# Six bodies for the steps of a pipelined gated-delta-rule and expert kernel, and its four engine orders written anew

## The chip, the cores and the metric

The kernel runs on all 8 cores of one Trainium2 chip. Each core computes one of the 8 batch rows of 256 tokens; nothing is exchanged between cores, but every core also normalizes and routes the tokens of the others, since the experts' gating needs to know which experts are active at all. The metric is the device time in microseconds (us) of the slowest core, as the median of the runs of one kernel.

## What is computed

The reference, cut to what matters:

```python
xn = layernorm(x)                                   # x: (8, 256, 256)
# attention branch: 16 key heads, 32 value heads, head size 128
qkv, z = xn @ W_qkv.T, xn @ W_z.T
q, k, v = split(silu(causal_conv4(qkv, conv_w)))
q, k = l2norm(q), l2norm(k)
beta, decay = sigmoid(xn @ W_b.T), exp(-exp(A_log) * softplus(xn @ W_a.T + dt_bias))
def step(state, (q, k, v, b, d)):
    state = state * d
    delta = (v - k @ state) * b
    state = state + outer(k, delta)
    return state, q @ state
y = rms_norm(scan(step) * silu(z)) * norm_w
s = y @ W_out.T
# expert branch: top 2 of 8
probs = softmax(gelu(xn @ rw1) @ rw2)
for e in range(8):
    Ye = gelu(xn @ w1[e] + b1[e]) @ w2[e] + b2[e]
    Ce = gelu(b1[e]) @ w2[e] + b2[e]
    # for each of the two choices k: weight * (Ye where e was chosen, else Ce), if any token chose e
out = x + s * silu(expert_sum)
```

## The kernel before, in words

The scan over tokens is replaced by the solution of a triangular system per head and half: the 256 tokens are two chunks of 128. For each key head (`x.j`, 0 to 15) the kernel projects q, k, v and z, convolves, forms the similarities, the matrices M and A of the two chunks (`matrix_MA`, tile M_A), inverts a unit triangular matrix in seven doubling levels (`level_start`, `level`, with `mask` on VectorE and `grow` on ScalarE between them), solves and corrects for both chunks (`solve`, `residual`, `correct`, `cross`), and forms the outputs (`outputs`, `gated`, `y_square`, `rms`, `out`, `add`). Every f32 operand is split into a high and a low f16 part, so each product is three f16 matmuls; the high parts of the weights come from DRAM by a casting DMA that GpSimd issues (`cast_head` into w_hi, `cast_expert` into expert_hi), the low parts are subtractions on GpSimd (`head_lo`, `expert_lo`). The first head and first expert unit are cast by ScalarE instead (`early_head`, also for head 1, and `early_expert`).

The work is a software pipeline of 18 steps (`STEPS = NJ + LAG`). In step s, `at_lag(0, ...)` handles head s (projection up to the similarities), `at_lag(1, ...)` head s - 1 (M_A and the inversion), `at_lag(2, ...)` head s - 2 (solve and output). Beside them stand half an expert's hidden layer (`hidden(s, i)`, four pieces in each step), an expert's second product in odd steps (`product`), its bias-only output in even steps (`bias_only`), and in even steps 2 to 14 the normalization and router of another core's tokens (`pair_stats`, `pair_normed`, `pair_transposes`, `pair_hi`, `pair_lo`, `pair_router`, `pair_hidden`, `pair_logits`). The routing proper is in steps 1 and 15 (`route`, `route_part`).

Every engine runs its own queue in order, and what stands where is written out by hand: the blocks of GpSimd, ScalarE, VectorE and TensorE each have an `even_step` and an `odd_step`, a plain list of stages, and `drive` calls the one or the other for each s (line 396). SyncE has one body for all steps and loads the raw weights, the rows of decays and the other cores' tokens. Stages wait for each other by semaphores; a stage whose operand is not there stops everything behind it on its engine.

Ahead of step 0 stands a prologue: layer norm, transposes, the projection of a and b, the router of the core's own tokens (`router_hidden(0)` on ScalarE, `logits_copy(0)` on VectorE, `router(0)` and `logits(0)` on TensorE), and the first part of the decays (`decays_a`). In step 0 follow `gelu_b1` (the Gelu of the experts' biases), `decays_b` and `decays_c`, whose rows SyncE stores to DRAM and reads back broadcast to all partitions (`load_rows`), for `decays` (E_incl) and GpSimd's `E_strict`.

Waits that the prediction speaks of: `head_lo(h, 0)` waits for the raw weights and for the cast DMA of head h (`s_wld`, `s_whd`); `add` waits for `s_yr`, which `rms` gives; `rms` waits for `y_mean`; `matrix_MA` waits for the similarities, `E_strict` and beta; `out(x, 1)` waits for `add(x, 0)`; and SyncE's `load_expert(u)` waits until `expert_lo(u - 2, 3)` is done:

```python
                elif part == 0:
                    pool.wait_ge(s_wld[h % HRAW], 16 * (h // HRAW + 1))
                    pool.wait_ge(s_whd[h % HRING], 16 * cast_number(h, HRING, EARLY_HEADS))
```

## Time and profile before

| | us |
|---|---|
| median of 3 runs | 453.54 |
| lowest and highest run | 452.56, 463.56 |
| the profiled execution | 453.29 |
| its span, slowest core (0) | 451.1 |
| span of the other cores | 447.7 to 450.4 |

The profile is of core 0 of that one execution, and the times in it count from the first instruction of that core. The difference between the execution's time and its span, 2.2 us, lies around the program. The page gives TensorE 383.8 us of busy time, VectorE 363.5, ScalarE 350.8 and GpSimd 314.5; these are sums over stages with different limits, so the prediction reads them stretch by stretch. DVE is VectorE, ACT is ScalarE, POOL is GpSimd, PE is TensorE and SP is SyncE; PEld is TensorE's weight load.

### The profile page before, as it was taken

How to read it: one execution, taken by the hardware profiler on the slowest of the kernel's cores; microseconds unless marked ns; L12 is line 12 of the kernel's file. 1: busy time of each engine (PE TensorE's matmuls, PEld its weight loads, DVE VectorE, ACT ScalarE, POOL GpSimd, SP SyncE). 2: the span in 40 equal slices, each digit the busy share in tenths (PEclk: the TensorE clock that was granted, in tenths of full speed). 3: DMA queues.
4: the chain of work that ended last, by engine and by line, in shares of the span. 5: the costliest groups of instructions: out<-in, count | busy, mean ns of one | idle time of the engine just before them, and what ended most of it. 6: DMA issues, size and time to landing. Idle time of an engine off the chain costs nothing. (4 is left out here: it accounts for less than half of the span.)

```text
span 451.1 us, 11879 instructions; the slowest of 8 cores (447.7 to 451.1 us)
## 1 busy us (share of the span) xinstructions
PE 383.8 (85%) x4122; PEld 327.1 (72%) x4122; DVE 363.5 (81%) x859; ACT 350.8 (78%) x752; POOL 314.5 (70%) x297
## 2 busy tenths in 40 slices
PE   0627788999889998999889998999899988997995
PEld 0424567797778976798769877897679877885773
DVE  3378979987997789888998799788989799997533
ACT  2787869688996979687978889687968898886730
POOL 3349867977787778796897778787888769547200
PEclk9967969999999999999999999999999999999995
DMA  7939959862699329863997249832975271000000
GB/s 171 234 48 263 229 101 175 231 144 48 106 213 245 71 40 198 175 175 50 142 278 166 46 92 244 213 63 49 208 234 121 49 186 39 2 3 1 1 2 23
DMA packets 19035, 57.30 MB, mean 127 GB/s; under 512 B 2264, under 2 KB 6816, under 8 KB 16928
## 3 DMA queue, kind: packets, MB, share of 16 engines
q1 hardware_dynamic: 14800, 43.16, 35.7%
q0 software_dynamic: 4176, 13.37, 20.1%
q8 instruction: 34, 0.56, 0.5%
q14 instruction: 25, 0.20, 0.2%
HBM read 69.58 MB, written 0.31 MB: 155 GB/s over the span
## 5 line engine op out<-in xcount | busy, mean ns | idle before, releaser
L1156 DVE TENSOR_TENSOR neg_P<-inv_B,level_masks 128x512 f16<-128x512 f32 (+1 forms) x112 | 72.4, 647 | 18.2 <-PE inv_B L1521 10.4
L510 POOL TENSOR_TENSOR expert_lo<-expert_raw,expert_hi 128x512 f16<-128x512 f32 x64 | 75.9, 1207 | 1.0 <-ACT expert_hi L650 1.0
L769 ACT CAST BT_XT<-inv_BT_XT 128x384 f16<-128x384 f32 x160 | 69.4, 493 | 6.8 <-PE inv_BT_XT L1547 6.3
L497 POOL TENSOR_TENSOR w_lo<-w_raw,w_hi 128x512 f16<-128x512 f32 x48 | 54.6, 1160 | 14.9 <-ACT w_hi L643 14.7
L571 POOL TENSOR_TENSOR y_rms<-y_mean_sq_eps,minus_half 128x4 f32<-128x4 f32 x16 | 24.1, 1509 | 50.1 <-DVE y_mean_sq_eps L1185 50.1
L1625 PE MATMUL z_out_ps<-w_out_scaled,yT 128*128 128x256 f32 x128 | 35.6, 403 | 8.2 <-DVE attn_sum L1198 7.7
L1086 DVE SCALAR_TENSOR_TENSOR conv<-qk_ps,conv_w,conv 128x255 f32<-128x255 f32 (+2 forms) x96 | 41.6, 475 | 1.2 <-ACT conv L715 0.8
L1086 DVE SCALAR_TENSOR_TENSOR conv<-v_ps,conv_w,conv 128x255 f32<-128x255 f32 (+2 forms) x96 | 41.6, 475 | 0.9
L1058 DVE TENSOR_TENSOR hidden_lo<-hidden,hidden_hi 128x256 f16<-128x256 f32 x64 | 38.6, 604 | 2.9 <-ACT hidden_hi L697 2.9
L552 POOL TENSOR_TENSOR M_lo<-M_A,M_hi 128x512 f16<-128x512 f32 x16 | 23.0, 1438 | 25.4 <-ACT M_hi L758 25.4
L1538 PE MATMUL inv_B<-neg_P,BT_XT 128*128 128x128 f16 (+1 forms) x320 | 30.8, 215 | 9.2 <-DVE neg_P L1156 6.8
L1423 PE MATMUL expert_ps<-expert_hi,hidden_hi 128*128 128x256 f16 x128 | 34.9, 273 | 0.0
L1423 PE MATMUL expert_ps<-expert_hi,hidden_lo 128*128 128x256 f16 x128 | 34.9, 273 | 0.0
L1423 PE MATMUL expert_ps<-expert_lo,hidden_hi 128*128 128x256 f16 x128 | 34.9, 273 | 0.0
L1198 DVE SCALAR_TENSOR_TENSOR attn_sum<-z_out_ps,y_rms,attn_sum 128x256 f32<-128x256 f32 x62 | 26.9, 475 | 9.2 <-PE z_out_ps L1625 8.7
L694 ACT ACTIVATE hidden<-expert_ps,b 128x256 f32<-128x256 f32 x64 | 30.5, 476 | 2.5 <-PE expert_ps L1405 1.4
L1538 PEld LDWEIGHTS inv_B<-neg_P,BT_XT 128*128 128x128 f16 x320 | 20.6, 98 | 15.6 <-DVE neg_P L1156 13.4
L1547 PE MATMUL inv_BT_XT<-BT_XT,neg_P 128*128 128x192 f16 x256 | 31.6, 246 | 0.0
L1625 PEld LDWEIGHTS z_out_ps<-w_out_scaled,yT 128*128 128x128 f32 x128 | 22.8, 198 | 11.9 <-issue 9.7
L1405 PE MATMUL expert_ps<-xT_hi,expert_hi 128*128 128x256 f16 x128 | 24.3, 271 | 6.9 <-ACT hidden L694 5.2
L697 ACT CAST hidden_hi<-hidden 128x256 f16<-128x256 f32 x64 | 25.9, 405 | 5.1
L1129 DVE SCALAR_TENSOR_TENSOR M_A<-qk_ps,beta_scaled,E_incl_strict 128x256 f32<-128x256 f32 x64 | 26.5, 476 | 2.3 <-POOL E_incl_strict L532 1.4
(290 smaller groups left out, 1351.0 us busy)
## 6 DMA issues: line engine op xcount, KB each, us to landing
expert_raw<-in_wffn SPq DMA_DIRECT2D x16, 1024.0 KB, 13.6
w_raw<-in_wattn SPq DMA_DIRECT2D x16, 768.0 KB, 13.2
expert_hi<-in_wffn POOLq DMA_DIRECT2D x15, 512.0 KB, 9.1
w_hi<-in_wattn POOLq DMA_DIRECT2D x14, 384.0 KB, 13.7
decay_rows<-decay_scratch SPq DMA_DIRECT2D x16, 256.0 KB, 14.0
w_out_raw<-in_wattn SPq DMA_DIRECT2D x16, 256.0 KB, 8.3
gin_rows<-gin_scratch SPq DMA_DIRECT2D x16, 128.0 KB, 12.0
x_other<-in_x SPq DMA_DIRECT2D x7, 256.0 KB, 18.9
```

The costliest lines, as they stand in the source:

```text
L497: g.tensor_tensor(wl[:, h % HRING, cols], wraw[:, h % HRAW, cols], wh[:, h % HRING, cols], ALU.subtract).then_inc(s_wlo, 1)
L510: g.tensor_tensor(el[:, u % ERING, cols], eraw[:, u % ERAW, cols], eh[:, u % ERING, cols], ALU.subtract).then_inc(s_elo, 1)
L694: a.activation(g32[:, n % 2], hid_ps, ACT.Gelu, bias=b1[:, n:n + 1]).then_inc(s_g32, 1)
L769: a.copy(XX[(k + 1) % 2][:, 2 * w:2 * w + 2], b_X[:, 2 * w:2 * w + 2, 0:P + HALF]).then_inc(s_X, 1)
L1058: v.tensor_tensor(gl[:, n % IC], g32[:, n % 2], gh[:, n % IC], ALU.subtract).then_inc(s_gl, 1)
L1086: ins = v.scalar_tensor_tensor(cv[:, m, old:], raw_ps[half][:, m % 2 * T:(m % 2 + 1) * T - old], cw[:, n:n + 1], cv[:, m, old:], ALU.mult, ...
L1156: v.tensor_tensor(nP[:, :, 0:wd], b_B[:, :, 0:wd], nmask[:, k:k + 1, 0:wd].to_broadcast([P, 4, wd]), ALU.mult).then_inc(s_nP, 1)
L1198: ins = v.scalar_tensor_tensor(acca[:, ch, :], rows(b_z)[:, ch, :], yr[x.p][:, ch, w:w + 1], (accf if last else acca)[:, ch, :], ALU.mult, ...
L1423: last = mm(eout[:, t, :], x[:, k, t * P:(t + 1) * P], w[:, slot, k * H:(k + 1) * H], start=(k == 0 and m == 0 and t == 0), stop=(k == IC ...
L1538: last = mm(b_B[:, u, 0:wd], left, nP[:, u, 0:wd], start=False, stop=(k == NLEV - 2), skip_group_check=True)
L1547: last = mm(b_X[:, u, 0:P + HALF], nP[:, u, :], old[:, u], start=False, stop=False, skip_group_check=True)
L1625: last = mm(rows(b_z)[:, ch, :], yT[x.p][:, w, ch * P:(ch + 1) * P], wos[:, x.p, w * H:(w + 1) * H], start=True, stop=True)
```

## The change

`drive` takes six bodies: for step 0, step 1, the even and the odd steps between, step 16 and step 17. GpSimd, ScalarE, VectorE and TensorE each get six lists; SyncE keeps one. The stages themselves are unchanged, and so is what each of them waits for. The router of the core's own tokens becomes the pair 0 of step 0 (`router_of`) on ScalarE, VectorE and TensorE and leaves the prologue; in the prologue of ScalarE `xT_hi(0)` now comes ahead of `early_head(0)`. In step 0 `gelu_b1` comes behind `decays_b`, which itself comes behind `early_head(1)` and both `newest`. All lists are in a new order.

```diff
+        def router_of(s):
+            return 0 if s == 0 else pair_of(s)
...
-        def drive(even_step, odd_step):
+        def drive(first, second, even, odd, next_to_last, last):
             for s in range(STEPS):
-                step = odd_step if s % 2 else even_step
+                step = odd if s % 2 else even
+                step = {0: first, 1: second, STEPS - 2: next_to_last, STEPS - 1: last}.get(s, step)
...
             def even_step(s, at_lag):
-                cast_expert(s + 1)
                 pair_rstd(s)
-                cast_head(s + 2)
...
                 expert_lo(s, 3)
-                at_lag(0, k_norm)
+                cast_head(s + 2)
...
+            xT_hi(0)
             early_head(0)
-            xT_hi(0)
             ready(act, s_ab, 0)
             a.copy(ab[:], b_v[0:W2, 0:N]).then_inc(s_abc, 1)
-            router_hidden(0)
             decays_a()
...
+            def first_step(s, at_lag):
+                early_head(s + 1)
+                at_lag(0, newest, 0)
+                at_lag(0, newest, 1)
                 if s == 0:
                     decays_b()
+                gelu_b1(s)
+                pair_hidden(s)
```

The order on GpSimd, in an even step before (steps 2 to 14). `w_hi` is the cast DMA of head s + 2, `w_lo` is `head_lo`:

```order
L486 DMA expert_hi<-in_wffn 128x2048
L515 TENSOR_TENSOR ln_var_eps<-ln_mean_var,ln_eps 128x2
L517 TENSOR_TENSOR ln_rstd<-ln_var_eps,minus_half 128x2
L475 DMA w_hi<-in_wattn 128x1536
L546 TENSOR_TENSOR A_lo<-M_A,A_hi 128x512
L558 TENSOR_TENSOR cross_lo<-M_A_cross,cross_hi 128x512
L497 TENSOR_TENSOR w_lo<-w_raw,w_hi 128x512 x3
L539 TENSOR_TENSOR qkT<-conv_silu,qkT 128x2x2x128
```

After the change, on GpSimd, from `rms` of an even step to `head_lo` in the odd step behind it; the odd step begins with the `expert_lo` below the first `w_hi`, and `qkT` and the other `w_lo` of the even step stand ahead of this piece:

```order
L576 TENSOR_TENSOR y_rms<-y_mean_sq_eps,minus_half 128x4
L537 TENSOR_TENSOR E_incl_strict<-E_incl_strict,small_inputs 128x512
L515 TENSOR_TENSOR expert_lo<-expert_raw,expert_hi 128x512
L532 TENSOR_TENSOR k_norm<-qk_square_sums,plus_half 128x2
L563 TENSOR_TENSOR cross_lo<-M_A_cross,cross_hi 128x512
L515 TENSOR_TENSOR expert_lo<-expert_raw,expert_hi 128x512
L480 DMA w_hi<-in_wattn 128x1536
L515 TENSOR_TENSOR expert_lo<-expert_raw,expert_hi 128x512
L557 TENSOR_TENSOR M_lo<-M_A,M_hi 128x512
L515 TENSOR_TENSOR expert_lo<-expert_raw,expert_hi 128x512
L480 DMA w_hi<-in_wattn 128x1536
L502 TENSOR_TENSOR w_lo<-w_raw,w_hi 128x512 x2
```

The first `w_hi` here is the DMA that the `w_lo` of the last row waits for; it moved from the start of the even step to its end. The second `w_hi` is for the next head.

VectorE in an even step before, from mask 4 (`neg_P`) to mask 5 and the first add (`attn_sum`):

```order
L1156 TENSOR_TENSOR neg_P<-inv_B,level_masks 128x512
L1179 TENSOR_TENSOR yT<-z_out_ps,silu_zT 128x512
L935 TENSOR_SCALAR x_other<-x_other,ln_mean_var,ln_rstd 128x256 x2
L1058 TENSOR_TENSOR hidden_lo<-hidden,hidden_hi 128x256
L1093 TENSOR_SCALAR qk_square_sums<-qk_ps 128x4
L1185 SCALAR_TENSOR_TENSOR y_mean_sq_eps<-z_out_ps,q_eps 128x4
L1058 TENSOR_TENSOR hidden_lo<-hidden,hidden_hi 128x256
L1156 TENSOR_TENSOR neg_P<-inv_B,level_masks 128x512
L1118 SCALAR_TENSOR_TENSOR E_incl_strict<-decay_rows,level_masks 128x512
L1198 SCALAR_TENSOR_TENSOR attn_sum<-z_out_ps,y_rms,attn_sum 128x256 x2
```

The same stretch of VectorE's even step after the change:

```order
L1272 TENSOR_TENSOR neg_P<-inv_B,level_masks 128x512
L1295 TENSOR_TENSOR yT<-z_out_ps,silu_zT 128x512
L1234 SCALAR_TENSOR_TENSOR E_incl_strict<-decay_rows,level_masks 128x512
L1272 TENSOR_TENSOR neg_P<-inv_B,level_masks 128x512
L1174 TENSOR_TENSOR hidden_lo<-hidden,hidden_hi 128x256 x2
L1051 TENSOR_SCALAR x_other<-x_other,ln_mean_var,ln_rstd 128x256 x2
L1301 SCALAR_TENSOR_TENSOR y_mean_sq_eps<-z_out_ps,q_eps 128x4
L1209 TENSOR_SCALAR qk_square_sums<-qk_ps 128x4
L1214 RECIPROCAL k_inverse_square_sum<-qk_square_sums 128x2
L1216 TENSOR_SCALAR q_eps<-qk_square_sums 128x2
L1314 SCALAR_TENSOR_TENSOR attn_sum<-z_out_ps,y_rms,attn_sum 128x256 x2
```

Mask 5, E_incl and the second hidden_lo moved ahead of `y_mean`, and both hidden_lo ahead of `x_other`.

ScalarE at the start, before (`L684` is b1's Gelu, the `exp_rows` are `decays_a`):

```order
L643 CAST w_hi<-w_raw 128x512 x3
L636 CAST xT_hi<-qk_ps 128x2x2x128
L827 COPY a_b_rows<-v_ps 64x256
L655 ACT_TABLE_LOAD
L655 ACTIVATE router_hidden<-expert_ps 128x256
L669 ACTIVATE exp_rows<-a_b_rows 32x256
L670 ACT_TABLE_LOAD
L670 ACTIVATE exp_a<-small_inputs 32x1
L672 ACTIVATE exp_rows<-exp_rows 32x256
L673 ACTIVATE exp_rows<-a_b_rows 32x256
L684 ACT_TABLE_LOAD
L684 ACTIVATE gelu_b<-b 128x64
```

The same queue after the change:

```order
L683 CAST xT_hi<-qk_ps 128x2x2x128
L690 CAST w_hi<-w_raw 128x512 x3
L874 COPY a_b_rows<-v_ps 64x256
L716 ACTIVATE exp_rows<-a_b_rows 32x256
L717 ACTIVATE exp_a<-small_inputs 32x1
L719 ACTIVATE exp_rows<-exp_rows 32x256
L720 ACTIVATE exp_rows<-a_b_rows 32x256
L690 CAST w_hi<-w_raw 128x512 x3
L762 ACTIVATE conv<-qk_ps,conv_w 128x256 x2
L762 ACTIVATE conv<-v_ps,conv_w 128x256 x2
L724 ACT_TABLE_LOAD
L724 ACTIVATE decay_rows_cut<-exp_rows 32x256
```

The router's and b1's Gelu with their table loads are gone from this stretch; the casts of the second head and four taps of the convolution now stand ahead of `decays_b` (`L724`).

## Rows read from the trace of the kernel before

**Rows 1.** Windows by step: us, busy (count) of PE, PEld, DVE, ACT, POOL; clock, DMA share, GB/s.

```profile
0.00:37.90 37.90, 15.09 (x86) 11.27 (x87) 18.60 (x46) 24.58 (x40) 16.90 (x27) 0.84 0.72 170
37.90:61.10 23.20, 15.19 (x164) 11.35 (x163) 22.24 (x54) 18.29 (x38) 17.86 (x18) 0.94 0.95 209
61.10:88.22 27.12, 24.64 (x245) 19.97 (x243) 23.50 (x54) 21.33 (x47) 22.38 (x22) 0.89 0.81 177
...
137.81:162.33 24.52, 23.45 (x269) 21.25 (x267) 19.20 (x47) 19.83 (x44) 18.62 (x18) 1.00 0.51 114
162.33:187.20 24.87, 22.29 (x252) 18.55 (x250) 22.90 (x55) 21.21 (x47) 20.77 (x21) 1.00 0.78 154
...
410.02:451.10 41.08, 31.47 (x303) 24.96 (x300) 20.43 (x49) 18.67 (x43) 7.73 (x7) 0.85 0.02 8
```

**Rows 2.** Timeline of the start: start, duration, engine, line, operation [idle before it].

```profile
18.98 1.28 ACT L684 ACT_TABLE_LOAD   x1
...
24.78 0.68 DVE L991 TENSOR_TENSOR_SCAN exp_rows<-decay_rows_cut,a_b_rows 32x256 f32<-32x256 f32 x1
...
27.38 0.34 SPq L433 DMA_DIRECT2D decay_rows<-decay_scratch  x1
...
33.19 1.22 DVE L1118 TENSOR_TENSOR_SCAN E_incl_strict<-decay_rows,level_masks 128x512 f32<-128x512 f32 x1
...
36.44 1.26 POOL L532 TENSOR_TENSOR E_incl_strict<-E_incl_strict,small_inputs 128x512 f32<-128x512 f32 x1
...
37.90 1.66 DVE L1129 SCALAR_TENSOR_TENSOR M_A<-qk_ps,beta_scaled,E_incl_strict 128x256 f32<-128x256 f32 x4 [1.39 <-POOL E_incl_strict L532]
```

**Rows 3.** Tile w_raw on SyncE's queue, window 5.5 to 6: the second head's load.

```profile
DMA to landing us min/median/max: 11.0/11.0/11.0
```

**Rows 4.** GpSimd's timeline over an odd and an even step.

```profile
142.89 1.16 POOL L552 TENSOR_TENSOR M_lo<-M_A,M_hi 128x512 f16<-128x512 f32 x1 [3.24 <-ACT M_hi L758]
...
157.28 2.00 POOL L571 TENSOR_TENSOR y_rms<-y_mean_sq_eps,minus_half 128x4 f32<-128x4 f32 x1 [2.60 <-DVE y_mean_sq_eps L1185]
...
165.97 0.60 POOL L475 DMA_DIRECT2D w_hi<-in_wattn  x1
...
169.76 3.39 POOL L497 TENSOR_TENSOR w_lo<-w_raw,w_hi 128x512 f16<-128x512 f32 x3
...
179.80 1.17 POOL L571 TENSOR_TENSOR y_rms<-y_mean_sq_eps,minus_half 128x4 f32<-128x4 f32 x1 [0.87 <-DVE y_mean_sq_eps L1185]
...
187.87 1.17 POOL L497 TENSOR_TENSOR w_lo<-w_raw,w_hi 128x512 f16<-128x512 f32 x1
```

**Rows 5.** Tile w_hi on GpSimd, window 88.1 to 88.4: first odd-step cast.

```profile
DMA to landing us min/median/max: 10.5/10.5/10.5
```

**Rows 6.** The same, window 335.3 to 335.5: last of the six.

```profile
DMA to landing us min/median/max: 11.1/11.1/11.1
```

**Rows 7.** The same, window 285.9 to 286.1: shortest of the six.

```profile
DMA to landing us min/median/max: 9.6/9.6/9.6
```

**Rows 8.** The same, window 187.1 to 187.4: longest of the six.

```profile
DMA to landing us min/median/max: 12.7/12.7/12.7
```

**Rows 9.** VectorE's timeline: the prologue's normalization, and an even step.

```profile
6.54 1.25 DVE L935 TENSOR_SCALAR x_normed<-x_tok,ln_mean_var,ln_rstd 128x256 f32<-128x256 f32 x2
...
177.06 2.02 DVE L935 TENSOR_SCALAR x_other<-x_other,ln_mean_var,ln_rstd 128x256 f32<-128x256 f32 x2
...
179.56 0.16 DVE L1185 SCALAR_TENSOR_TENSOR y_mean_sq_eps<-z_out_ps,q_eps 128x4 f32<-128x4 f32 x1
```

**Rows 10.** TensorE's timeline: out 1 and similarities in pairs, last solve.

```profile
160.40 1.10 PE L1625 MATMUL z_out_ps<-w_out_scaled,yT 128*128 128x256 f32 x4 [0.96 <-DVE attn_sum L1198]
...
182.90 0.82 PE L1503 MATMUL qk_ps<-qkT 128*128 128x256 f16 x6
...
427.66 0.27 PE L1566 MATMUL solve_ps<-R_hi,XT_final 128*128 128x128 f16 x2 [0.36 <-ACT XT_final L779]
```

**Rows 11.** Tile expert_hi on GpSimd, window 103.3 to 103.5: a cast with nothing else in flight.

```profile
DMA to landing us min/median/max: 5.3/5.3/5.3
```

543 lines of the change are left out of this document (392 added, 151 removed).

## The prediction

> **What bounds the kernel now.** I read the stretches by step first, then the timeline of the start, then the timelines of GpSimd, VectorE and TensorE over one odd and one even step, then the landing times of the weight transfers. A step is measured here from the start of one M_A product on VectorE to the next one. [rows 1] show the shape: 37.90 us until the first M_A (steps 0 and the prologue), 23.20 for step 1, 27.12 for step 2, then pairs of an odd step (24.52) and an even one (24.87), together 49.39, six of them for steps 3 to 14, one more odd step, and 41.08 for the last two. In the odd step TensorE is busy 23.45 of 24.52, in the even step VectorE 22.90 of 24.87. So neither alone bounds a pair: an order can win at most 24.52 - 23.45 + 24.87 - 22.90 = 3.0 us of a pair, and it can lose as much as it makes a queue wait. GpSimd has the least work (18.62 and 20.77), but its queue waits in order as well.
>
> **The start.** The chain to the first M_A runs through the decays: ScalarE computes them between table loads (the Gelu one of b1 is in [rows 2], 1.28 us), VectorE's scan ends at 25.46, the rows go to DRAM and are read back (issue 27.38, used at 33.19, so 5.8 us), E_incl takes 1.22, and E_strict starts only at 36.44, because two pieces of expert_lo stand ahead of it on GpSimd. M_A starts at 37.90 [rows 2]. The change takes the router's and b1's Gelu out, so two to three loads of 1.28 leave ScalarE ahead of the first exponentials, and xT_hi goes ahead of early_head(0). But it puts early_head(1), newest 0 and newest 1 ahead of decays_b. The second w_raw is issued at 5.63 and lands 11.0 later, at 16.6 [rows 3]; three casts of 0.55 and two pairs of taps (0.8 each) end at 19.95; then Ln (load 1.28, operation 0.4), the load and Exp (1.28 + 0.5) end at 23.4; the scan follows 1.1 later, at 24.5 against 25.46. So of some 5 us taken out of the chain 1 us arrives. Read back from 26.45, with 6.6 us instead of 5.8, since the cast of w_hi is now issued at about 20.7 and shares the transfer engines (bounds 5.8 and 9), the rows land at 33.0; E_incl to 34.2, E_strict to 35.5, with qk_lo done before it; M_A at 35.6: **-2.3** (bounds 0 and -3.5).
>
> **Step 1.** VectorE is busy 22.24 of 23.20 [rows 1], partly by the routing of its own tokens, whose small dependent operations wait for one another; the new order spreads them between masks and frees the hidden_lo pieces from them. Against it, E_strict stands early in GpSimd's queue and waits for the second decay_rows. I take GpSimd: from that landing (about 45) E_incl and E_strict end at 47.4, then w_out, w_lo, M_lo, expert_lo and qk_lo (1.56 + 4 x 1.13) at 53.5, similarities 0.8, and two us of VectorE's tail: M_A at 56.5, a step of 20.9: **-2.3** (bounds +1 and -4).
>
> **Steps 2 and 15.** In the even body level_start comes ahead of correct 0 on TensorE, and mask 0 ahead of the cross product on VectorE, which gives back some of VectorE's 1.97 idle: -0.7 in step 2. Step 15 has no head to cast: -0.4. Both are bounded by 0 and by -1.5.
>
> **The six pairs, steps 3 to 14.** Here the table of the order has one edit that I take for the decisive one. cast_head(s + 2) issues the cast DMA of w_hi, and head_lo of that head waits for it. In the kernel before, both bodies issue it near their start: the cast of the even step at 165.97 is used 21.9 us later (w_lo at 187.87, with no wait ahead of it) [rows 4]. After the change the even body issues it as its very last entry, and the odd body wants it as its fifth. Between stand expert_lo, M_lo, expert_lo and one DMA issue, 3 x 1.13 + 0.65 = 4.0 us. What such a cast takes with expert_raw issued just ahead of it is shown by the six casts at the start of odd steps: the first of them 10.5 and the last 11.1, the shortest 9.6, the longest 12.7 [rows 5 to 8]; I take 10.8. GpSimd's queue then stands for about 10.8 - 0.65 - 4.0 = 6.2 us, against the waits of 3.24 and 2.60 that it has in the odd step now [rows 4]. Behind head_lo wait rms, whose y_rms VectorE's add needs, and E_strict, which the next M_A needs.
>
> The pair as one chain, from an even M_A:
> - to y_mean. Before 17.2 (162.33 to 179.56 [rows 9]). Now both first hidden_lo and pair_normed come ahead of it. The second hidden_hi is ready at about 16.6, then 0.35 and 1.95 (the two x_other pieces, 2.02 in [rows 9]) and 0.1: 19.0.
> - GpSimd from y_mean to the cast: rms 1.17, E_strict 1.26, expert_lo 1.13, k_norm 0.7, cross_lo 1.16 and 0.5 of waiting for cross_hi, which now stands behind the router's Gelu on ScalarE, expert_lo 1.13: 7.05, cast issued at 26.05.
> - landing: 10.8, at 36.85.
> - GpSimd from there to the end of rms: three w_lo 3.39 [rows 4], two expert_lo 2.26, qk_lo 1.13, w_out 1.56, a DMA issue 0.6, A_lo 1.13, rms 1.17: 11.24, at 48.1.
> - add 0 0.95; TensorE out 1 (1.10 for four, 0.93 to the next), level 6 0.25, similarities 0.82 [rows 10]; the next even M_A at 51.0.
>
> That is +1.6 for a pair and **+9.6** for six. The landing's ends (9.6, 12.7) make +0.4 and +3.5. Of pair_normed I know two sizes: 2.02 here and 1.25 for the same pair of operations in the prologue [rows 9]. With 1.25 a pair loses 0.7 less.
>
> The Trainium skill, "SBUF — State Buffer", says of the port pair that VectorE and GpSimd share that it is an exclusive lock, and that tensor_scalar can enter a mode that takes it. By that rule the 2.02 is a wait for expert_lo, and at its new place, beside an idle GpSimd, pair_normed would take 1.25 and the whole kernel 451.4; by the row it stays 2.02 and the sum stands.
>
> **The last two steps.** The level chain of head 15 is no longer held behind the interleaved filler as much: before, the solve of step 17 starts at 427.66, 17.6 after M_A [rows 10]; walking the new bodies (levels at some 1.6 us each, out 1 standing ahead of the last solve) gives 16.1. In the last step each product piece only changes places with a step of the solve; cross and outputs come as late as before. **-1.5** (bounds 0 and -3).
>
> **Sum.** The profiled execution took 453.3 (span 451.1 and 2.2 around it), 0.2 under the median of the runs, 453.5. 453.3 - 2.3 - 2.3 - 0.7 + 9.6 - 0.4 - 1.5 = 455.7: no change that a measurement of this kernel can tell, which is about 2%, or 9.1 us.
>
> **Rivals.**
> *The cast is hidden after all (faster).* If the w_hi cast lands within the 4.0 us of work ahead of head_lo, or GpSimd reaches the end of the even step early enough, the odd step is bound by TensorE again. Then my walk of both bodies gives 24.15 for each, 48.3 for a pair, -1.1 x 6 = -6.4 (of at most 3.0 x 6), and 453.3 - 7.2 - 6.4 = 439.7. For it: an expert_hi cast, which is larger, landed in 5.3 when nothing else was in flight [rows 11]. Against it: expert_raw is released by the same expert_lo that stands just ahead of the cast, so something is in flight.
> The Trainium skill, "DMA: Bandwidth & Descriptors", section on the anatomy of a GpSimd DMA, fits such a transfer at 2.0 us plus its bytes at 436 GB/s; an estimate from it for the 384 KB cast is 2.9 us, which would hide it and make this rival true. No transfer of [rows 5 to 8] is within three times of it.
> *The cast is slow and its wait grows (slower).* The same mechanism with the longest landing, 12.7: GpSimd stands 8.1 us at head_lo, a pair is 52.9, +3.5 x 6 = +21, and 453.3 - 7.2 + 21 = 467. For it: the loads of a pair are now released closer together, and y_rms took 2.00 in the odd step [rows 4]. It decides from a landing of 11.9 on: (9.1 + 7.2) / 6 = 2.7 a pair.
> *The chain of the decays does not get shorter.* If early_head(1) or the shared transfers hold the rows as late as before, the first two terms vanish: 460. The sign of the forecast stays; it is inside my range.
>
> **How the numbers follow.** Forecast and the third rival, within 2%: 0.50. The hidden cast, with other gains of the new order that I can't see in a walk: 0.27. The slow cast: 0.23. The range 440 to 467 reaches to both rivals' values; the forecast's own is 447 to 462.
>
> **What would show it.** Right: GpSimd's first w_lo in odd steps has 4 to 8 us idle ahead of it, released by the w_hi DMA; even steps come out near 24.2 and odd ones near 26.9; VectorE's add 0 in odd steps waits for y_rms; the first M_A starts at 35 to 36. Wrong: odd steps of 24.5 or less, or w_hi landing in under 6 us; then the total is near 440. If even steps grow beyond 25, the walk of hidden_lo and pair_normed was wrong.

## The result and the profile after

The changed kernel took 466.5 us (median of four runs) against 453.9 for the kernel before on the same chip: ratio 1.027, 95% interval 1.023 to 1.031, slower. (One run on each side, 476.9 and 463.6 us, fell in a slower state of the chip with a lower clock on some cores; the ratio leaves both out, and the other three runs of the changed kernel have a median of 465.2.) The forecast was 455.7 and no change; the measured time lies at the upper end of its range, 440 to 467.

The profiled execution took 463.0 (span 461.1, on core 7; before 453.3 and 451.1, on core 0). The windows by step, from one M_A to the next as in [rows 1]: us, busy time (count) of PE, PEld, DVE, ACT and POOL, granted clock, DMA share, GB/s.

```profile
0.00:37.12 37.12, 14.95 (x80) 10.67 (x81) 20.58 (x46) 21.50 (x37) 19.07 (x29) 0.82 0.76 190
37.12:62.97 25.85, 18.15 (x149) 13.79 (x149) 20.89 (x54) 19.66 (x41) 14.43 (x14) 0.80 0.78 176
62.97:87.62 24.65, 21.37 (x253) 18.31 (x254) 20.99 (x55) 20.85 (x46) 19.68 (x20) 1.00 0.57 167
87.62:118.11 30.49, 26.24 (x264) 22.14 (x265) 20.35 (x46) 20.99 (x46) 20.12 (x19) 0.91 0.54 105
118.11:142.67 24.56, 21.89 (x253) 18.49 (x252) 20.92 (x53) 20.50 (x45) 18.43 (x19) 0.97 0.53 162
...
421.47:461.10 39.63, 30.24 (x310) 24.63 (x310) 20.48 (x48) 19.07 (x44) 8.96 (x8) 0.87 0.03 8
```

Stretch by stretch against the forecast (the starts of M_A are read from VectorE's timeline):

| stretch | before | forecast | after | after less before |
|---|---|---|---|---|
| to the first M_A | 37.90 | -2.3 | 37.12 | -0.8 |
| step 1 | 23.20 | -2.3 | 25.85 | +2.65 |
| step 2 | 27.12 | -0.7 | 24.65 | -2.5 |
| steps 3 to 14 | 297.1 | +9.6 | 308.4 | +11.3 |
| step 15 | 24.72 | -0.4 | 25.43 | +0.7 |
| last two | 41.08 | -1.5 | 39.63 | -1.45 |

These are the slowest cores of two executions, core 0 before and core 7 after. As means over all eight cores the differences are -0.7 for the start, +2.6 for step 1, -1.2 for step 2, +7.1 for steps 3 to 14 (297.5 and 304.6; single cores 300.4 to 308.4 after) and -0.8 for the last two.

The odd steps took 30.49, 26.16, 28.38, 26.24, 25.77 and 25.59 (mean 27.1, forecast 26.85), the even ones 24.3 on average (forecast 24.15). GpSimd's timeline from the end of an even step to the middle of the odd one answers to [rows 4]:

```profile
89.41 0.61 POOL L480 DMA_DIRECT2D w_hi<-in_wattn  x1
90.05 1.17 POOL L515 TENSOR_TENSOR expert_lo<-expert_raw,expert_hi 128x512 f16<-128x512 f32 x1
92.36 1.16 POOL L557 TENSOR_TENSOR M_lo<-M_A,M_hi 128x512 f16<-128x512 f32 x1 [1.14 <-ACT M_hi L805]
93.47 1.16 POOL L515 TENSOR_TENSOR expert_lo<-expert_raw,expert_hi 128x512 f16<-128x512 f32 x1
94.58 0.57 POOL L480 DMA_DIRECT2D w_hi<-in_wattn  x1
100.79 2.27 POOL L502 TENSOR_TENSOR w_lo<-w_raw,w_hi 128x512 f16<-128x512 f32 x2 [5.65 <-DMA w_hi<-in_wattn]
...
105.26 2.07 POOL L544 TENSOR_TENSOR qkT<-conv_silu,qkT 128x512 f16<-128x512 f32 x1
107.31 1.99 POOL L571 TENSOR_SCALAR w_out_scaled<-w_out_raw,norm_w 128x512 f32<-128x512 f32 x1
...
112.12 1.04 POOL L576 TENSOR_TENSOR y_rms<-y_mean_sq_eps,minus_half 128x4 f32<-128x4 f32 x1
113.15 1.25 POOL L537 TENSOR_TENSOR E_incl_strict<-E_incl_strict,small_inputs 128x512 f32<-128x512 f32 x1
```

The first w_lo stands 5.65 us for the cast issued at 89.41, and y_rms comes with no wait of its own, long after y_mean, where in [rows 4] it had waited 2.60 us for it. The page names the same in the chain that ended last (by engine, by line) and in the group of w_lo (busy, mean ns, idle before it and its releaser):

```profile
POOL 30%; PE 17%; issue 17%; DMA 16%; DVE 12%; ACT 6%; SPq 1%; POOLq 0%; DVEq 0%; ACTq 0%
DMA w_hi<-in_wattn 12%; POOL expert_lo L515 8%; POOL w_lo L502 7%; PE z_out_ps L1817 4%; POOL w_out_scaled L571 3%; POOL A_lo L551 3%; DVE conv L1202 3%; POOL qkT L544 2%; DMA w_raw<-in_wattn 2%; PE expert_ps L1597 2%; PE z_out_ps L1642 2%; POOL E_incl_strict L537 2%; DVE neg_P L1272 2%; POOL expert_hi L491 1%; DMA decay_rows<-decay_scratch 1%
...
L502 POOL TENSOR_TENSOR w_lo<-w_raw,w_hi 128x512 f16<-128x512 f32 x48 | 56.8, 1196 | 25.6 <-DMA w_hi<-in_wattn 20.4
```

The six waits sum to 20.4 us. In step 3 TensorE lost its clock too: the granted clock was 1.00 until 110, TensorE then stood 3.80 us, and from 114.3 to 118.1 the clock was 0.50, its lower level (1.2 GHz). The four matmuls of out 1 took 2.04 us and the similarities 1.46, against 1.10 and 0.82 in [rows 10]. In step 7 it stood 2.23 us and had 0.50 for the 2.5 us behind that:

```profile
114.29 2.04 PE L1817 MATMUL z_out_ps<-w_out_scaled,yT 128*128 128x256 f32 x4 [3.80 <-DVE attn_sum L1314]
...
116.61 1.46 PE L1695 MATMUL qk_ps<-qkT 128*128 128x256 f16 x6
...
215.54 2.05 PE L1817 MATMUL z_out_ps<-w_out_scaled,yT 128*128 128x256 f32 x4 [2.23 <-DVE y_mean_sq_eps L1301]
```

The landing itself was shorter than the 10.8 us of the forecast: 11.2 in step 3, then 9.0, 9.8, 8.0, 7.5 and 8.4, mean 9.0 (the answer for the first of the six):

```profile
DMA to landing us min/median/max: 11.2/11.2/11.2
```

Yet step 11, whose cast came only 1.88 us late, still took 25.77. There y_rms waited for y_mean, and y_mean was late because the scan E_incl took 3.25 us, not the 1.22 of [rows 2]. GpSimd's queue of that place:

```profile
312.85 1.17 POOL L515 TENSOR_TENSOR expert_lo<-expert_raw,expert_hi 128x512 f16<-128x512 f32 x1
313.97 1.16 POOL L551 TENSOR_TENSOR A_lo<-M_A,A_hi 128x512 f16<-128x512 f32 x1
317.02 1.04 POOL L576 TENSOR_TENSOR y_rms<-y_mean_sq_eps,minus_half 128x4 f32<-128x4 f32 x1 [1.89 <-DVE y_mean_sq_eps L1301]
```

And VectorE's:

```profile
312.98 3.25 DVE L1234 TENSOR_TENSOR_SCAN E_incl_strict<-decay_rows,level_masks 128x512 f32<-128x512 f32 x1
316.14 0.73 DVE L1174 TENSOR_TENSOR hidden_lo<-hidden,hidden_hi 128x256 f16<-128x256 f32 x2
316.80 0.15 DVE L1301 SCALAR_TENSOR_TENSOR y_mean_sq_eps<-z_out_ps,q_eps 128x4 f32<-128x4 f32 x1
```

The scan ends 1.1 us after A_lo does, as if it had begun there. Step 11 is no exception: only in step 3 does y_rms follow without a wait. In steps 5 to 13 it waited 0.78, 0.78, 1.89, 1.89 and 0.43 us for y_mean, which stood 21.0 to 22.3 us behind M_A. In steps 5, 7 and 13 the scan was short or nearly so (1.23, 1.77, 1.23), and the two hidden_lo behind it took 3.18, 3.38 and 2.61 us, beside expert_lo and A_lo, instead of 0.73. Those of step 5, on VectorE:

```profile
161.13 3.18 DVE L1174 TENSOR_TENSOR hidden_lo<-hidden,hidden_hi 128x256 f16<-128x256 f32 x2
```

So two theories stood: the late cast alone, or the late cast and the rest of the orders.

### The profile page after: what moved, and what is told of

Same layout as the page of the kernel before. It is cut to its first block, busy times and chain, and to the rows that moved or that the text cites. A ratio compares the mean times of both kernels' runs of the same rounds, so it can differ in the third digit from the quotient of the medians.

```text
span 461.1 us, 11877 instructions; the slowest of 8 cores (451.5 to 461.1 us)
## 1 busy us (share of the span) xinstructions
PE 387.8 (84%) x4122; PEld 325.8 (71%) x4122; DVE 361.6 (78%) x859; ACT 351.9 (76%) x751; POOL 301.1 (65%) x297
## 4 chain that ended last, share of the span: by engine, by line
POOL 30%; PE 17%; issue 17%; DMA 16%; DVE 12%; ACT 6%; SPq 1%; POOLq 0%; DVEq 0%; ACTq 0%
DMA w_hi<-in_wattn 12%; POOL expert_lo L515 8%; POOL w_lo L502 7%; PE z_out_ps L1817 4%; POOL w_out_scaled L571 3%; POOL A_lo L551 3%; DVE conv L1202 3%; POOL qkT L544 2%; DMA w_raw<-in_wattn 2%; PE expert_ps L1597 2%; PE z_out_ps L1642 2%; POOL E_incl_strict L537 2%; DVE neg_P L1272 2%; POOL expert_hi L491 1%; DMA decay_rows<-decay_scratch 1%
## 5 line engine op out<-in xcount | busy, mean ns | idle before, releaser
L1272 DVE TENSOR_TENSOR neg_P<-inv_B,level_masks 128x512 f16<-128x512 f32 (+1 forms) x112 | 72.0, 643 | 16.9 <-PE inv_B L1713 10.8
L515 POOL TENSOR_TENSOR expert_lo<-expert_raw,expert_hi 128x512 f16<-128x512 f32 x64 | 73.8, 1160 | 8.4 <-ACT expert_hi L697 7.4
L502 POOL TENSOR_TENSOR w_lo<-w_raw,w_hi 128x512 f16<-128x512 f32 x48 | 56.8, 1196 | 25.6 <-DMA w_hi<-in_wattn 20.4
L1817 PE MATMUL z_out_ps<-w_out_scaled,yT 128*128 128x256 f32 x128 | 38.3, 426 | 15.3 <-DVE y_mean_sq_eps L1301 7.7
L1174 DVE TENSOR_TENSOR hidden_lo<-hidden,hidden_hi 128x256 f16<-128x256 f32 x64 | 37.5, 604 | 7.9 <-ACT hidden_hi L744 7.8
L576 POOL TENSOR_TENSOR y_rms<-y_mean_sq_eps,minus_half 128x4 f32<-128x4 f32 x16 | 16.7, 1045 | 41.2 <-DVE y_mean_sq_eps L1301 41.2
L1314 DVE SCALAR_TENSOR_TENSOR attn_sum<-z_out_ps,y_rms,attn_sum 128x256 f32<-128x256 f32 x62 | 27.1, 479 | 19.9 <-PE z_out_ps L1817 15.3
L563 POOL TENSOR_TENSOR cross_lo<-M_A_cross,cross_hi 128x512 f16<-128x512 f32 x16 | 18.5, 1157 | 31.5 <-ACT cross_hi L810 31.5
L1597 PE MATMUL expert_ps<-xT_hi,expert_hi 128*128 128x256 f16 x128 | 24.8, 275 | 10.4 <-ACT hidden L741 8.1
L1730 PEld LDWEIGHTS inv_B<-neg_P,BT_XT 128*128 128x128 f16 x320 | 21.9, 102 | 11.4 <-DVE neg_P L1272 8.8
L744 ACT CAST hidden_hi<-hidden 128x256 f16<-128x256 f32 x64 | 25.9, 405 | 5.1
```

The costliest lines, as they stand in the source:

```text
L502: g.tensor_tensor(wl[:, h % HRING, cols], wraw[:, h % HRAW, cols], wh[:, h % HRING, cols], ALU.subtract).then_inc(s_wlo, 1)
L515: g.tensor_tensor(el[:, u % ERING, cols], eraw[:, u % ERAW, cols], eh[:, u % ERING, cols], ALU.subtract).then_inc(s_elo, 1)
L1174: v.tensor_tensor(gl[:, n % IC], g32[:, n % 2], gh[:, n % IC], ALU.subtract).then_inc(s_gl, 1)
L1272: v.tensor_tensor(nP[:, :, 0:wd], b_B[:, :, 0:wd], nmask[:, k:k + 1, 0:wd].to_broadcast([P, 4, wd]), ALU.mult).then_inc(s_nP, 1)
L1597: last = mm(hid_ps, w[:, slot, kk * I + k * P:kk * I + (k + 1) * P], x[:, kk, :], start=(m == 0 and kk == 0), stop=(m == 2 and kk == KH - 1))
L1730: last = mm(b_B[:, u, 0:wd], left, nP[:, u, 0:wd], start=False, stop=(k == NLEV - 2), skip_group_check=True)
```

## The experiments

Times are medians; each ratio is to the kernel before on the same chip. "Step 1" is that of the profiled core, the slowest of its execution; "odd" and "even" are its means over steps 3 to 14.

| kernel | us | ratio (95%) | step 1 | odd | even |
|---|---|---|---|---|---|
| before | 453.5 | | 23.2 | 24.5 | 25.0 |
| changed | 466.5 | 1.027 (1.023 to 1.031) | 25.9 | 27.1 | 24.3 |
| cast_early | 450.3 | 0.993 (0.991 to 0.996) | 27.2 | 24.6 | 24.3 |
| cast_after_strict | 450.2 | 0.993 (0.991 to 0.996) | 28.6 | 24.6 | 24.8 |
| before_cast_late | 518.3 | 1.141 (1.135 to 1.147) | 39.2 | 33.6 | 25.0 |
| middle_alone | 471.8 | 1.044 (1.037 to 1.050) | 23.5 | 28.3 | 24.5 |
| ends_alone | 456.9 | 1.008 (1.005 to 1.011) | 25.5 | 24.7 | 25.0 |
| gap | 463.5 | 1.023 (1.020 to 1.027) | 25.4 | 26.9 | 24.7 |
| cast_early_decays_late | 460.2 | 1.013 (1.008 to 1.019) | 25.3 | 25.3 | 25.4 |
| cast_early_strict_late | 453.6 | 0.999 (0.996 to 1.002) | 27.7 | 24.6 | 24.6 |
| cast_early_route_late | 456.6 | 1.008 (1.006 to 1.010) | 32.1 | 24.6 | 24.8 |
| old_start_cast_early | 450.7 | 0.991 (0.986 to 0.995) | 24.9 | 24.6 | 24.6 |
| cast_early_old_second | 446.4 | 0.985 (0.983 to 0.987) | 23.5 | 24.6 | 24.5 |
| old_second_MA_first | 447.1 | 0.986 (0.983 to 0.989) | 23.6 | 24.6 | 24.7 |

### The late cast: undone, moved by a dose, and put into the old order

cast_early, in GpSimd's even body:

```diff
                 pair_rstd(s)
+                cast_head(s + 2)
                 at_lag(1, A_lo)
...
                 expert_lo(s, 3)
-                cast_head(s + 2)
```

> The changed kernel with one line moved back: in GpSimd's even body cast_head(s+2) stands second again, not last, so the load with cast of the odd step's weights is issued about 20 us sooner. Theory A (the wait for w_hi is the price of the longer pairs, and all of it comes back): the six waits of w_lo for w_hi, 20.4 us together, go to nearly 0, and the profiled time falls by about that, 463.0 - 20.4 = 442.6. Theory B (the wait shares its place with another: in step 11 y_rms still waited 1.89 us for VectorE's y_mean although w_hi came only 1.88 us late, since E_incl took 3.25 us there beside two multiplications of GpSimd): the waits go to 0, every odd step becomes about as long as the shortest that wait for y_mean, 25.6 us, sum of the odd steps 162.6 -> 153.6, profiled time 454, ratio to the kernel before 0.995 to 1.005. Rival C (the stall is hidden, the rest of the orders costs): under 3 us of change, 460 to 463.

All six waits went. The twelve steps took 293.5 us instead of 308.4, with every odd step at 24.57 to 24.65. That is 14.9 us for this one line on the slowest cores (10.8 as a mean over the eight, 304.6 to 293.8), and it leaves the new orders of these steps 3.5 us ahead of the old ones (297.1). Theory A (442.6) gave too much back, B (454) too little: each odd step still waits 1.89 us for y_mean, as B has it, but comes out a microsecond shorter than its 25.6. GpSimd at the place of the wait:

```profile
96.93 0.62 POOL L480 DMA_DIRECT2D w_hi<-in_wattn  x1
97.58 2.28 POOL L502 TENSOR_TENSOR w_lo<-w_raw,w_hi 128x512 f16<-128x512 f32 x2
...
107.03 1.16 POOL L551 TENSOR_TENSOR A_lo<-M_A,A_hi 128x512 f16<-128x512 f32 x1
```

And VectorE's scan beside it, 1.98 us long in every odd step here, not 3.25:

```profile
107.30 1.98 DVE L1234 TENSOR_TENSOR_SCAN E_incl_strict<-decay_rows,level_masks 128x512 f32<-128x512 f32 x1
109.20 0.73 DVE L1174 TENSOR_TENSOR hidden_lo<-hidden,hidden_hi 128x256 f16<-128x256 f32 x2
109.85 0.15 DVE L1301 SCALAR_TENSOR_TENSOR y_mean_sq_eps<-z_out_ps,q_eps 128x4 f32<-128x4 f32 x1
```

So part of B's floor of 25.6 was itself the cast's work: a late GpSimd has expert_lo and A_lo side by side with the scan or the hidden_lo behind it, and an early one only the rest of A_lo.

cast_after_strict moves the line by four entries only:

```diff
                 at_lag(0, E_strict)
+                cast_head(s + 2)
                 expert_lo(s, 2)
...
                 expert_lo(s, 3)
-                cast_head(s + 2)
```

> The changed kernel with the one line cast_head(s+2) moved up by four operations in GpSimd's even body, from the end to behind E_strict: expert_lo 2, k_norm, cross_lo and expert_lo 3 (5.4 us with the wait of cross_lo) now follow it. The waits of w_lo for w_hi were 5.65, 3.44, 4.18, 2.37, 1.88 and 2.83 us. Theory (price = landing less the work queued between, dose for dose): all waits go to 0 or, in step 3, 0.3 us, odd steps 24.6 us and the twelve steps 294 as in cast_early, time 450. Rival (a cast issued there shares the DMA engines with the loads of the step and lands later, or the wait moves to the loads of experts): odd steps over 25.2 us, time over 453.

The waits were 0 in all six steps, the odd steps 24.57 to 24.69, the time 450.2: as the theory has it. (One even step, step 4, took 27.45 on the profiled core, so the twelve steps took 296.4.) Nor did the cast land later: at its new place it took 5.7, 4.4, 4.3, 4.3, 4.9 and 4.5 us, half of the 9.0 that it took 5.4 us of work later. At the end of the body its neighbour is the load of expert_raw, which expert_lo 3 releases; that this load makes the difference was not tried by itself.

```profile
86.38 0.60 POOL L480 DMA_DIRECT2D w_hi<-in_wattn  x1
87.00 1.17 POOL L515 TENSOR_TENSOR expert_lo<-expert_raw,expert_hi 128x512 f16<-128x512 f32 x1
...
94.39 1.15 POOL L557 TENSOR_TENSOR M_lo<-M_A,M_hi 128x512 f16<-128x512 f32 x1 [1.77 <-ACT M_hi L805]
```

before_cast_late is the kernel before with its one line at the end of the even body:

```diff
                 cast_expert(s + 1)
                 pair_rstd(s)
-                cast_head(s + 2)
...
                 at_lag(0, k_norm)
+                cast_head(s + 2)
```

> The kernel before with the one line cast_head(s+2) moved to the end of GpSimd's even body; nothing else is new. In its odd body w_lo of the next head stands second, so the wait is at the very start of the body. Theory (the late cast is the whole price of the longer pairs, in any order): w_lo waits about 9 less 1 to 2 us for w_hi, 6 to 8 us in each of six odd steps; GpSimd has 2.6 us of wait for y_mean per odd step to give, so each pair gets 3 to 5 us longer: 453.3 + 18 to 30 = 471 to 483. Rival (the price hangs on the new order of the odd body, and the old one hides the wait): under 5 us, 453 to 458.

It took 518.3 us, 14% more, beyond the theory's 471 to 483 and far from the rival. Its odd body wants w_lo second, with only one more DMA issue between:

```profile
102.48 1.19 POOL L475 DMA_DIRECT2D w_hi<-in_wattn  x2
113.77 1.15 POOL L497 TENSOR_TENSOR w_lo<-w_raw,w_hi 128x512 f16<-128x512 f32 x1 [10.11 <-DMA w_hi<-in_wattn]
```

The waits were 10.1, 11.5, 11.4, 8.4, 10.2 and 6.7 (mean 9.7), and the odd steps grew by 9.1 on average: nearly the whole wait, where I had let 3 us of it be covered by the old wait for y_mean. Step 0 is an even body as well, and step 1 took 39.2. The new odd body has two expert_lo, M_lo and a DMA issue ahead of w_lo, 5.7 us from the one issue to the end of the other in step 3 (with 1.14 of waiting for M_hi); there the same line costs 2.5 us a pair.

### The middle and the ends apart

middle_alone calls the new even and odd bodies from the old `drive` for steps 2 to 15 only:

```diff
                 step = odd_step if s % 2 else even_step
+                if 1 < s < NJ:
+                    step = odd_mid if s % 2 else even_mid
```

> The kernel before, with the new even and odd bodies in steps 2 to 15 alone; its start, steps 0 and 1, and its last two steps stay. If the costs add up by stage: the twelve steps 3 to 14 take 308 us as in the changed kernel (297.1 before), step 2 gives back 1 to 2.5, step 15 costs 0.7: 453.3 + 11.3 + 0.7 - 1.5 = about 464, ratio 1.02 to 1.028. Rival (the new start sets when the loads fall, and so the stall): the middle alone costs under 5 us, 455 to 458.

471.8, slower than either forecast, and than the whole change. Step 2 (24.2), step 15 (25.4) and the start came out as expected, but the same twelve bodies took 316.7: the casts landed in 11.5, 10.9, 10.7, 9.6, 8.7 and 11.0 us (mean 10.4) and the waits were 4.8 on average, against 9.0 and 3.4 in the changed kernel, whose bodies of these steps are the same. Over the eight cores the twelve steps took 309.9 against 304.6. The price of a transfer that is issued too late thus changes with what ran before it; what shifts the landings I did not isolate.

ends_alone has the old even and odd bodies, on all four engines, in steps 2 to 15 and everything else new; the head of GpSimd's list:

```diff
             def even_step(s, at_lag):
+                cast_expert(s + 1)
                 pair_rstd(s)
+                cast_head(s + 2)
                 at_lag(1, A_lo)
+                at_lag(1, cross_lo)
...
```

> The changed kernel with the old even and odd bodies in steps 2 to 15: its start, first, second, last but one and last bodies stay. By stage: start -0.8, step 1 +2.65, last two -1.45, the middle as before: 453.3 + 0.4 = 453.7, and 451 if step 2's -2.5 belongs to the new step 1 (work taken ahead there). Ratio 0.99 to 1.00. Rival (start and step 1 cost more than the stages show, since the old bodies meet loads at other times): 456 or more.

456.9: the rival. The last two steps took 38.5 (over the cores 38.9 against 40.2 before), step 1 took 25.5, but step 2 took 30.4 behind it (26.1 to 30.4 over the cores, mean 28.1), where the new even body took 24.65 and the old one behind the old step 1 took 27.1 (over the cores 24.5 and 25.7). In middle_alone the new even body took 24.2 behind the old step 1. The gain of step 2 (-2.5, over the cores -1.2) is therefore the new even body's, not work that the new step 1 took ahead.

### GpSimd and VectorE beside each other

gap moves two operations of GpSimd's odd body behind rms:

```diff
                 cast_expert(s + 1)
-                expert_lo(s, 3)
-                at_lag(1, A_lo)
                 at_lag(2, rms)
+                expert_lo(s, 3)
                 at_lag(0, E_strict)
+                at_lag(1, A_lo)
```

> The changed kernel with two lines moved in GpSimd's odd body: expert_lo 3 and A_lo stand behind rms and E_strict instead of ahead of rms, so that GpSimd stands idle (it waits for y_mean) while VectorE's scan E_incl runs. Theory B (the scan is held up by GpSimd's multiplications beside it): E_incl takes 1.2 to 1.5 us in all odd steps (now 1.45, 1.23, 1.77, 3.73, 3.25, 1.23), y_mean comes that much sooner, and the steps in which it was long get 1 to 2 us shorter; besides rms loses two operations (2.3 us) ahead of it in the steps that wait for w_hi. Sum: steps 3, 5, 7 with 2.3 us less, steps 9 and 11 about 2 less: 463.0 - 8 = 455. Rival (the scan's time does not hang on GpSimd, or both operations are wanted at once elsewhere): E_incl still over 3 us in some step, time 460 to 464.

The first half of the theory holds in the main: E_incl took 1.52, 1.68, 1.29, 1.22, 1.23 and 1.75 in the odd steps, and y_mean of steps 7 to 11 stood 19.9 us behind M_A, where it had stood 22.3, 21.6 and 21.1. The second half fell: 463.5, the rival's figure. E_strict and the two moved operations now run without a gap behind rms, beside the last small operations of VectorE ahead of M_A, and beta_scaled took 1.11 us there, 0.15 in the same step of the changed kernel:

```profile
269.40 0.88 DVE L1174 TENSOR_TENSOR hidden_lo<-hidden,hidden_hi 128x256 f16<-128x256 f32 x1 [0.20 <-ACT hidden_hi L744]
270.20 1.11 DVE L1224 TENSOR_TENSOR beta_scaled<-gin_beta_cols,k_inverse_square_sum 128x4 f32<-128x4 f32 x1
271.24 0.86 DVE L1314 SCALAR_TENSOR_TENSOR attn_sum<-z_out_ps,y_rms,attn_sum 128x256 f32<-128x256 f32 x2
272.02 0.86 DVE L1245 SCALAR_TENSOR_TENSOR M_A<-qk_ps,beta_scaled,E_incl_strict 128x256 f32<-128x256 f32 x2
```

Steps 7 to 13 all came to 25.72 us, 5.9 of it behind y_mean, where cast_early has 4.7; so what y_mean won was lost again behind it.

cast_early_decays_late takes the scan out of the way of y_mean:

```diff
                 at_lag(2, gated)
-                at_lag(0, decays)
...
                 at_lag(2, y_mean)
+                at_lag(0, decays)
```

> As cast_early, and in VectorE's even and odd bodies decays (the scan E_incl) stands behind y_mean instead of ahead of it. In cast_early y_rms waited for y_mean in every step (1.89 us in odd, 1.42 in even ones) and the scan ahead of y_mean took 1.98 and 2.62 us beside GpSimd's work, against 1.22 in the kernel before. Theory (the scan, long because GpSimd works beside it, holds up y_mean and with it the step): y_mean comes about 2 us sooner, rms waits for nothing, E_incl itself is short again while GpSimd waits, or its length costs nothing; odd steps 24.57 -> 23 to 23.5, even 24.2 -> 23.5, profiled time 450 -> 440 to 444. Rival (another chain of the same length stands behind y_mean, TensorE's matmuls or GpSimd's E_strict behind the later scan): under 1.5 us of change over all twelve steps, 449 to 452.

Wrong, and with the opposite sign: 460.2. From step 1 on the scans all took 1.21 to 1.23 us, but y_mean of the odd steps stood at 19.9 us as before, so in cast_early the scan's 1.98 had not been what held it: with the scan out of the way VectorE waits for ScalarE's hidden_hi. The first row below is VectorE's, the second GpSimd's:

```profile
110.00 0.43 DVE L1174 TENSOR_TENSOR hidden_lo<-hidden,hidden_hi 128x256 f16<-128x256 f32 x1 [1.02 <-ACT hidden_hi L744]
...
110.58 1.89 POOL L576 TENSOR_TENSOR y_rms<-y_mean_sq_eps,minus_half 128x4 f32<-128x4 f32 x1 [1.89 <-DVE y_mean_sq_eps L1301]
```

Now the scan stands between y_mean and mask 5, on the way to the next M_A, and beside it y_rms takes 1.89 us instead of 1.05; which of the two carries the price was not separated. Odd steps came to 25.3, even ones to 25.4. A scan of 1.98 us costs nothing at its old place; with one of 3.25, in step 11 of the changed kernel, y_mean stood at 21.1 instead of 19.9.

### Step 1

Over eight cores the first M_A starts at 37.9 us before and 37.2 after, step 1 takes 23.3 and 25.8, and the third M_A starts at 86.9 and 87.5 (in cast_early 36.8, 25.7 and 87.1). The granted clock of step 1, as a mean over the cores, was 0.90 before, 0.78 after and 0.78 in cast_early. Two guesses at a single cause came first.

cast_early_strict_late, GpSimd's second body:

```diff
                 expert_lo(s, 0)
-                at_lag(0, E_strict)
                 at_lag(1, w_out)
...
                 at_lag(1, A_lo)
+                at_lag(0, E_strict)
```

> As cast_early, and in GpSimd's second body E_strict stands behind A_lo, ahead of the third w_lo, instead of fifth in the row. In cast_early GpSimd stood 6.66 us (9.78 in the changed kernel) at it for VectorE's scan of step 1, with w_lo, M_lo, expert_lo, qk_lo and A_lo behind it. Theory (this wait is why step 1 got longer): step 1 falls from 27.2 to 23.5 to 24.5 us, as long as in the kernel before (23.2), and step 2 stays at 24.7: 450.3 - 3 = 447. Rival (VectorE's row, with the router's parts and the convs ahead of the decays, sets step 1): step 1 within 0.7 us of 27.2, 449 to 451.

453.6 us, slower than either forecast. The wait at E_strict, 9.78 us in the changed kernel (first row below), was gone, but GpSimd then stood 11.23 us at qk_lo for ScalarE's qkT (second row, of this run). Step 1 took 27.7 (over the cores 27.8, where cast_early has 25.7) and step 2 two microseconds more; over the cores the third M_A came at 90.7. The longest wait on GpSimd was not the price of step 1.

```profile
50.98 1.26 POOL L537 TENSOR_TENSOR E_incl_strict<-E_incl_strict,small_inputs 128x512 f32<-128x512 f32 x1 [9.78 <-DVE E_incl_strict L1234]
...
60.44 1.16 POOL L544 TENSOR_TENSOR qkT<-conv_silu,qkT 128x512 f16<-128x512 f32 x1 [11.23 <-ACT qkT L788]
```

cast_early_route_late, VectorE's second body:

```diff
                 at_lag(1, mask, 1)
-                route_part(s, 2)
-                route_part(s, 3)
...
                 at_lag(1, mask, 4)
+                route_part(s, 2)
...
                 at_lag(1, mask, 5)
+                route_part(s, 3)
```

> As cast_early, and in VectorE's second body the router's parts 2 and 3 (eleven operations of about 0.2 us, 44.1 to 46.3 in the changed kernel) stand behind mask 4 and mask 5, where the kernel before had them, instead of ahead of the first convolution of step 1. Over eight cores step 1 takes 25.7 us in cast_early and 23.3 in the kernel before. Theory (these operations hold up the convolutions and the masks, TensorE waits for them, and its clock stays down): step 1 falls by 2 us or more, to 23.2 to 23.8, time 448. Rival (not this but the order on TensorE or ScalarE): step 1 within 0.7 us of 25.7, time 449.5 to 451.

Worse again: 456.6 us, and step 1 took 31.1 over the cores. Where they stand now, the router's operations come ahead of the last convolutions and beside a busy GpSimd; where cast_early has them, VectorE would have waited anyway (here the conv behind mask 1 waits 2.64 us for ScalarE's first tap). They grew by some 2.6 us in all, which is half of the 5.4 that the step grew; the rest is not explained. Their lengths:

```profile
47.69 0.88 DVE L1202 SCALAR_TENSOR_TENSOR conv<-v_ps,conv_w,conv 128x255 f32<-128x255 f32 x2 [2.64 <-ACT conv L762]
...
54.16 1.17 DVE L1137 SCALAR_TENSOR_TENSOR own_probs<-own_first,own_probs 128x16 f32<-128x16 f32 x1
...
55.57 0.87 DVE L1115 TENSOR_TENSOR own_second<-own_probs,own_second_prob 128x16 f32<-128x16 f32 x1
56.48 1.07 DVE L1116 TENSOR_TENSOR own_second<-own_second,small_inputs 128x16 f32<-128x16 f32 x1
```

Then the body as a whole. cast_early_old_second takes the old odd body for step 1 on all four engines:

```diff
             def second_step(s, at_lag):
                 head_lo(s + 1, 0)
-                cast_expert(s + 1)
-                cast_head(s + 2)
-                expert_lo(s, 0)
-                at_lag(0, E_strict)
...
```

> As cast_early, with the body of step 1 on all four engines as in the kernel before (its odd body); first, even, odd and last bodies stay new. By stage over eight cores: first M_A 36.8 as in cast_early, step 1 23.3 as before, step 2 24.4: third M_A at 84.5 instead of 87.1, time 450.3 - 2.6 = 447.7, ratio 0.987. Rival (the start's gain is only lent: step 1 then waits for the same loads as before): third M_A at 86 or more, time 449 to 451.

446.4 us, the fastest so far: 1.5% less than the kernel before (1.3 to 1.7%), an interval clear of no change though short of the 2% that the forecast asks of one, and by the two ratios 4.0% less than the changed one. First M_A over eight cores 36.65, step 1 22.5, third M_A 83.6, a microsecond better than forecast. So step 1's price is its new body, and the start's gain is real; which of the four lists carries the price stays open, since the two single moves tried on them both made it worse. The clock of step 1 rose with it, from 0.78 to 0.93 over the cores; whether the lower clock lengthened the step or the step's waits lowered the clock, no run separates.

old_start_cast_early takes the start and the first two bodies from the kernel before instead:

```diff
+                if 1 < s < NJ:
+                    step = odd_mid if s % 2 else even_mid
+                step = {STEPS - 2: next_to_last, STEPS - 1: last}.get(s, step)
```

> The start and the bodies of steps 0 and 1 of the kernel before, the new even and odd bodies with cast_head(s+2) early, and the new last but one and last bodies. By stage: start and step 1 as before 61.1 to 61.8, step 2 24.2 (as in middle_alone), twelve steps 293.5 (as in cast_early), step 15 25.4, last two 39.6: the sum 444.6 and 2.2 us around the span: 447, ratio 0.985. Rival (the new first and second bodies hand the middle a better start, as step 2's 30.4 us in ends_alone hint that bodies of different families meet badly): step 2 over 26 us, 450 or more.

450.7, the rival's figure, with a step 2 of 25.9 over the cores, just under the rival's 26. Over the cores the first M_A comes at 37.9, step 1 takes 23.5 and the third M_A comes at 87.3, against 83.6 with the new start and the old second body: that is nearly all of the 4 us between them. Step 2 has the same body in both and takes 25.9 and 24.4, so the new start helps beyond the first M_A.

### The last operations ahead of the first M_A

```profile
32.13 1.30 DVE L1234 TENSOR_TENSOR_SCAN E_incl_strict<-decay_rows,level_masks 128x512 f32<-128x512 f32 x1 [2.33 <-DMA decay_rows<-decay_scratch]
...
34.80 1.11 DVE L1224 TENSOR_TENSOR beta_scaled<-gin_beta_cols,k_inverse_square_sum 128x4 f32<-128x4 f32 x1
35.83 0.22 DVE L1166 TENSOR_TENSOR gelu_b_hi_lo<-gelu_b,gelu_b_hi_lo 128x64 f16<-128x64 f32 x1
35.97 0.15 DVE L1128 TENSOR_REDUCE own_reduced<-own_logits 128x2 f32<-128x16 f32 x1
36.16 0.93 DVE L1129 TENSOR_TENSOR own_shifted<-own_logits,own_reduced 128x16 f32<-128x16 f32 x1
37.12 1.66 DVE L1245 SCALAR_TENSOR_TENSOR M_A<-qk_ps,beta_scaled,E_incl_strict 128x256 f32<-128x256 f32 x4
```

These are VectorE's rows of the changed kernel; they answer to the end of [rows 2]. In old_second_MA_first three of them stand behind M_A:

```diff
                 at_lag(0, beta_scaled)
-                gelu_b1_lo(s)
...
-                route_part(s, 0)
                 at_lag(1, matrix_MA)
+                route_part(s, 0)
+                gelu_b1_lo(s - 1)
```

> As cast_early_old_second (446.4 us), and on VectorE the rounding rest of GELU of b1 (0.22 us) and the router's part 0 (own_reduced 0.15, own_shifted 0.93 us) stand behind the first M_A instead of ahead of it. Over eight cores the first M_A starts at 36.65 in cast_early_old_second. Theory (these small operations are the last thing ahead of the first M_A, which the new start has not moved as far as was predicted): first M_A 1.0 to 1.3 us sooner, 35.5 over eight cores, the third M_A at 82.5 instead of 83.6, time 445.3. Rival (M_A then waits for E_strict, for beta_scaled or for the similarities, or step 1 loses what the start gains, since route_part 0 now stands ahead of mask 0): first M_A under 0.5 us sooner or third M_A at 83.2 or later, time 446 to 447.5.

Each holds in part; the time is the rival's. The first M_A came at 35.45 over eight cores, 1.2 sooner, as the theory says. But step 1 took 23.9 instead of 22.5, the third M_A came at 83.9, and the time was 447.1, the same as without the move. A microsecond won at the first M_A was not kept through step 1.

## Why the prediction was right or wrong

- **The late cast is the decisive edit, and it stalls GpSimd:** right, and shown by four kernels (the changed one, cast_early, cast_after_strict and before_cast_late). Its path was right in one step of six: I let the stall reach M_A through rms and E_strict on GpSimd, but outside step 3 rms had to wait for y_mean, and the late GpSimd reached M_A through VectorE, whose scan or hidden_lo were held up beside expert_lo and A_lo (y_mean at 21.0 to 22.3 us where cast_early has 19.9). Its size was a mixture. The forecast had the landing at 10.8 and the wait at 6.2; they were 9.0 and 3.4, and the 4 to 8 us of idle that I gave as its sign held in two steps of six (5.65 and 4.18). The work queued between was 5.7 us in step 3, with a wait for M_hi, where I had 4.65. The forecast issued the cast at 26.05 us behind M_A (measured 25.8 to 26.4). From the landing to the next M_A it had 14.15 us; a pair took 51.4 in all, so 16.4 were spent. In step 3 the surplus is the lower clock and qk_lo and w_out at 2.07 and 1.99 us, in step 7 the lower clock and hidden_lo; in steps 9 and 11 it is the scan held up beside GpSimd. Two errors of opposite sign left +9.6 against +11.3.
- **What the middle would be without the stall:** mis-sized. The rival with a hidden cast took 24.15 for each step and gave 439.7. cast_early measures 24.58 and 24.34, so the gain of the new orders is 3.5 us over the twelve steps, not 6.4, and its time is 450.3.
- **The slow rival:** its figure, 467, was met (466.5 for the median), its mechanism not. The landing never reached 11.9. The 7.3 us between forecast and profiled execution are step 1 (+4.95), the start (+1.5), the pairs (+1.7), step 15 (+1.1) and step 2 (-1.8), less 0.3 around the program.
- **Start, -2.3:** this step failed in part. Over the cores E_incl starts at 32.0 instead of 33.2, so the decays came 1.2 us sooner, and 0.5 of it went to VectorE's row: convolution 1,0, scales, beta_scaled at 1.11 and the router's part 0 all stand between E_incl and M_A. I had followed only the chain through GpSimd's E_strict, which ended at 34.8.
- **Step 1, -2.3:** the wrong sign, and the largest miss. I walked GpSimd's queue from the landing of decay_rows (about 45); but E_incl stood on VectorE behind the router's parts, two convolutions and a mask, at 49.69, and the third queue, TensorE, ran at a clock of 0.80 against 0.94. That shows where my walk was wrong, not what lengthens the step: with the old body in its place 3.2 us were won back over the cores (25.7 to 22.5), though the second E_incl starts later there, at 56.2 against 48.2. Which operation of the new body it is stays open.
- **Step 2, -0.7:** right in sign. On the profiled cores it was too small (-2.5, with the clock at 0.89 in [rows 1] and 1.00 after); over the eight cores step 2 went from 25.7 to 24.5, -1.2.
- **Step 15, -0.4:** +0.7; the old body took 24.72 in ends_alone, so the new odd body is 0.7 longer there, without a cast to wait for.
- **Last two steps, -1.5:** -1.45 on the profiled cores, -0.8 over the eight.
- **pair_normed:** I kept the 2.02 of [rows 9] and put the other value down to a rule. At its new place the two operations take 0.73 in all seven pairs, with GpSimd standing idle for y_mean. By the Trainium skill, "SBUF — State Buffer", section "Who interferes with whom", the port pair that VectorE and GpSimd share is an exclusive lock. The trace agrees here and for the scan (1.2 us beside a waiting GpSimd, 3.25 and 3.73 beside two subtractions), though not beside every operation: in step 5 the scan took 1.23 while GpSimd was at w_out_scaled. I had not looked at the small operations, where 0.15 us became 1.1. Of the total it changed little: even steps came to 24.3, not 24.15.

```profile
L1051 DVE TENSOR_SCALAR x_other<-x_other,ln_mean_var,ln_rstd x14: 403/406/408, 80.9 to 388.8; 128x256 f32<-128x256 f32 x14
```

- **The chances:** slower had 0.23 of them; what I held likeliest, no change (0.50), did not come, and the time is inside the range because the range reached to the slow rival. The terms of the two steps that I had only walked on one queue were entered with narrow bounds (+1 and 0 at worst), and step 1 fell outside its own.

## What to carry to other kernels

A DMA issue is an instruction with a due time: what counts is the work queued between it and the first instruction that waits for it. Here 5.4 us more of it was worth 15 us of 450, and the same line in an order without that work cost 65. When hand-written orders are rewritten, time each step body alone (all of its engines together) before the whole: of this change one line and one body cost some 19 us, and the rest was a gain of 1.5%. And a queue walk for one step has to be made on every engine; the longest wait on one of them need not be the price.

## What the runs showed of the hardware

- The same 384 KB cast landed in 4.3 to 5.7 us behind E_strict, in 7.5 to 11.2 at the end of the body, and in 14.6 to 17.0 at the start of even steps before. In cast_early, with no expert_hi cast issued just ahead of it, it landed in 4.4 to 8.2 at the start of the even body. What else was in flight differs between these places; which part of it counts was not isolated.
- The scan E_incl (128x512, f32) took 1.21 to 1.23 us where GpSimd waited or was at y_rms, 1.98 to 2.62 in cast_early's steps 2 to 13, beside A_lo or w_lo, and 3.25 and 3.73 in the changed kernel beside expert_lo and A_lo back to back. Two-input operations of 0.15 to 0.17 us took 0.87 to 1.17 beside GpSimd; the reduction between them (own_second_prob) stayed at 0.17.
- It goes both ways: y_rms on GpSimd took 1.05 us in cast_early and 1.89 with VectorE's scan beside it.
- TensorE's granted clock was 1.00, then 0.50 after the engine had stood 3.80 us (step 3), and again after 2.23 us (step 7).
- Freeing the scan (1.2 instead of 1.98 us) and ending the waits of GpSimd at E_strict, each a clear gain on its own row, made the kernel slower both times.
